# Two 16-head attentions: row maxima from bfloat16 products over all keys of a tile, scores of all four row groups into four banks

## The chip, the cores and the metric

The kernel runs on one core of a Trainium2 chip as one program. The metric is the device time of one execution in microseconds, the median of three runs. TensorE's clock has two levels here, 2.4 GHz (a granted clock of 1.00 in the rows) and 1.2 GHz (0.50).

## The reference

The reference is a stack of eight sublayers over eight sequences of 512 tokens and 128 features: each adds the normed output of an attention or a feed-forward part to the stream. Two of the eight are attentions with 16 heads, and only these are touched. The strict one has heads of 8, and masked scores count as zero, not as minus infinity, so that a softmax row also holds the masked keys:

```python
att = jnp.einsum('bhqe,bhke->bhqk', q, k) / jnp.sqrt(jnp.float32(he))
mask = jnp.tril(jnp.ones((c, c), dtype=att.dtype), k=-1)
att = jax.nn.softmax(att * mask, axis=-1)
out = jnp.einsum('bhqk,bhke->bhqe', att, v)
```

The other has heads of 4, rotated queries and keys and the usual causal mask (`jnp.where(causal, scores, -jnp.inf)`). A softmax may subtract any number near a row's maximum: the quotient is the same.

## The kernel before

Sequences go in pairs. A loop of three rounds and a copy of its body (names with `_last`) run all eight sublayers for one pair each, so each of the two attentions runs four times. In the trace the strict one's tensors are `l2a_*` (function `l2_attn`), the other's `l2r_*` (`l2_ffn_attention`). Both use the class `Attention16`.

Heads lie four to a row group: 32 partitions of the four that TensorE can feed with separate small products at once. `q_head` holds four copies of the queries, each with one head of every group left and the others zero; `k_head` the keys. A query tile is 128 queries of one sequence, in the order 0, 1, 3, 2 of the tile's place in its sequence, for both sequences: eight tiles `n`. Tile `j` needs `j + 1` blocks of 128 keys, so there are 20 steps `(n, kt)`, and every step has two halves (row groups 0 and 1, then 2 and 3).

For a tile, first the row maxima of all 16 heads are found. TensorE writes scores with queries on the partitions into a ring of four banks (`pe_max_piece`, L1951: fp32 products of one head and one block of keys; a mask product comes first, L1940, where a bank holds several heads), and DVE reduces them: L2155 for tiles with one or two key blocks, L2152, a reduction with the mask added, for the longer ones. What DVE reduces at a time is a unit; `PER_BANK` says how many heads one has. DVE negates the maxima (L2160, `shift`), TensorE transposes them (`pe_shift`, L2039), ScalarE copies them to SBUF (L2228), and SyncE writes them with four DMAs as one more row of every head into `q_head` (`sync`, L2278), so that the scores come out with the maximum subtracted.

The scores proper have keys on the partitions (`pe_scores`, L1982, fp32). ScalarE takes the exp of a bank of four heads (L2260, `P`), and TensorE multiplies it with values (`pe_values`, L2031), two halves later (`PV_LAG`). GpSimd zeroes what the mask excludes in a tile's last block (`pool_masks`). At a tile's end ScalarE copies the sums (L2246), TensorE transposes them (`pe_token`, L2046), DVE divides (`dve_finish`, L2176 to L2189), and TensorE and ScalarE turn the output (`pe_turn`, L2053; L2237). The strict attention also needs sums of the values over masked keys (`pe_suffix`, L2065; copied at L2223).

The order of everything on TensorE is a static list by halves. `spread_maxima` gives each half up to two units beside its scores, of the other two row groups, and two more behind the values where a tile is late; `turn_at` holds the small turns. A half waits for three score banks by

```python
if 2 * h + 1 >= self.BANKS:
    pe.wait_ge(s["p_ready"], 2 * h + 2 - self.BANKS)
```

and everything that passes through the ring of four banks claims them in that list's order.

Before the loop comes a prelude: projections, four copies of the keys by DVE (`dve_keys`, L2105) and of the queries by ScalarE (`act_queries`, L2214) for both sequences, the maxima of the first two tiles (`pe_first_max`), one shift, the values, a zeroing of the output bank, and six products into a score bank (`KICK`, L2080).

Of the kernel before, what the change touches and what calls it, by code (L numbers as in the profile page):

```python
# [1795 lines left out]
class Attention16:  # L1796
# [5 lines left out]
    SEMS = (" q_heads k_heads v_ready first_psum suffix_ready slot_psum max_ready shift_ready shiftT_ready shift_rows"  # L1802
            " e_ready s_ready p_ready p_masked pv_done sums_ready token_read o_norm oT_ready ")
    RING, BANKS, P_RING, PV_LAG, KICK = 4, 3, 8, 2, 6
# [3 lines left out]
    def __init__(self, nc, ctx, b, s, name, hd, strict):  # L1808
# [13 lines left out]
        self.q, self.k = sb("q_head", [128, PAIR, 4, S]), sb("k_head", [128, PAIR, 4 if strict else 1, S])  # L1822
        self.vh = sb("v_head", [128, PAIR, NT, H16, self.W])
# [13 lines left out]
        self.s_bank = [bank(f"score{i}") for i in range(self.BANKS)]  # L1837
# [5 lines left out]
    def count(self):  # L1843
# [3 lines left out]
        self.halves = 2 * len(self.steps)  # L1847
        self.token_read = "token_read" if self.strict else "o_norm"
        self.seq = [(n, g, 0) for n in range(2) for g in range(4)]
        self.beside, self.extra = [[] for _ in range(self.halves)], [[] for _ in range(self.halves)]  # L1850
        self.turn_at = [[] for _ in range(self.halves + 8)]
# [3 lines left out]
        if self.strict:  # L1855
            for i, h in enumerate((2, 4, 5)):
                self.turn_at[h].append(("suffix", i, "suffix_ready", i + 1))
        for n in range(len(self.tiles)):
            last = 2 * self.first[n + 1] - 1 + self.PV_LAG
            self.turn_at[last + 1].append(("token", n, self.token_read, n + 1))  # L1860
            self.turn_at[last + 3].append(("oT", n, "oT_ready", n + 1))
        self.slot, self.freed = {}, []
        for i in range(4):
            self.place("max", i, "max_ready", i + 1)
# [3 lines left out]
        for h in range(len(self.turn_at)):  # L1868
            if h < self.halves:
                for i in self.beside[h] + self.extra[h]:  # L1870
                    self.place("max", i, "max_ready", i + 1)
            for turn in self.turn_at[h]:
                self.place(*turn)

    def spread_maxima(self):

        left, due = [], {}
        for n in range(2, len(self.tiles)):
            due[n] = 2 * self.first[n] - (2 if n < 4 else 3)
            left += [(n, u, pair) for u in range(0, 4, self.PER_BANK[self.tiles[n][0]]) for pair in ((2, 3), (0, 1))]  # L1880
        for h in range(self.halves):
            late = max([sum(m <= n for m, _, _ in left) - (due[n] - h) for n in due if due[n] > h] + [0])
            wanted = tuple(g for g in range(4) if g not in self.groups(h))
            for into in (self.beside[h], self.extra[h])[0:2 if late > 0 else 1]:
                if not left:
                    break
                n = left[0][0]
                fits = [x for x in left if x[0] == n and x[2] == wanted]
                if into is self.beside[h] and not fits:
                    fits = [x for x in left if x[0] == n + 1 and x[2] == wanted]  # L1890
                n, u, pair = x = (fits or left)[0]
                left.remove(x)
                into += [len(self.seq), len(self.seq) + 1]
                self.seq += [(n, g, u) for g in pair]
                if not any(m == n for m, _, _ in left):
                    self.turn_at[h + 1].append(("shift", n, "shiftT_ready", n + 1))
# [5 lines left out]
    def groups(self, h):  # L1902
        return (0, 1) if h % 2 == 0 else (2, 3)

    def ended(self, h):

        h -= self.PV_LAG
        return self.steps[h // 2][0] if h > 0 and h % 2 and (h + 1) // 2 in self.first else None


# [12 lines left out]
    def first_bank(self, i):  # L1923

        return (*self.s_bank, self.o_bank)[i - 4]
# [17 lines left out]
    def pe_max_piece(self, pe, i, view, r, done):  # L1943

        n, g, u = self.seq[i]
        j, p = self.tiles[n]
        hb = self.PER_BANK[j]
        if r < hb * (j + 1):
            c, kt = r // (j + 1), r % (j + 1)
            rows, keys = slice(32 * g, 32 * g + 32), slice(kt * 128, (kt + 1) * 128)  # L1950
            ins = pe.matmul(view[:, c, keys], self.q[rows, p, u + c, j * 128:(j + 1) * 128],  # L1951
                            self.k[rows, p, self.key_copy(u + c), keys], start=hb == 1 and r == 0, stop=True,
                            skip_group_check=True)
            if r + 1 == hb * (j + 1):
                ins.then_inc(done, 1)

    def pe_first_max(self, pe, n):
# [3 lines left out]
        if n == 0:  # L1961
            views, done = [self.max_view(i, self.claim(pe, "max", i)) for i in units], s["slot_psum"]
        else:
            views, done = [self.max_view(i, self.first_bank(i)) for i in units], s["first_psum"]
        pe.wait_ge(s["q_heads"], n + 1)
        pe.wait_ge(s["k_heads"], n + 1)
        for i, view in zip(units, views):
            self.pe_max_mask(pe, i, view)
        for r in range(4):
            for i, view in zip(units, views):  # L1970
                self.pe_max_piece(pe, i, view, r, done)
# [1974 lines left out]
```

## Time and profile before

| | us |
|---|---|
| median of three runs | 3696.27 (3695.82 to 3705.57) |
| span of the profiled execution | 3714.3 |
| first exp to last pair of exps, `l2a`, first run | 96.6 |
| the same, `l2r` | 91.5 |

All durations come from the profiled execution. In the page each engine's busy time stands with its share of the span; a line's group gives its operation, its count, its busy time, the mean of one, and the idle time of its engine before it with what ended most of that. In a timeline a row has its start, its length, the engine, the line, and in brackets the idle time before it.

### The profile page before, as it was taken

The page shows a single profiled execution, that of the slowest core. Times are in us where ns is not written, and L with a number is a line of the kernel's source. Part 1 is how long each engine was busy: PE and PEld are TensorE (multiplying, and loading weights), DVE is VectorE, ACT ScalarE, POOL GpSimd, SP SyncE. Part 2 cuts the span into 40 slices and gives each one's busy share as a digit, 9 for nine tenths or more (in the row PEclk, how much of TensorE's full clock was granted, in tenths as well). Part 3 has the DMA queues.
Part 4 walks back from the last instruction along what each step waited for, and adds up shares of the span by engine and source line. Part 5 has one row for each costly group of instructions (what it writes and reads, how often), then busy time and mean ns, then how long its engine had stood idle before and what let it go on. Part 6 is the DMA issues. An engine that isn't in the chain of part 4 may idle for free. (4 is left out here: it accounts for less than half of the span.)

```text
span 3714.3 us, 89913 instructions
## 1 busy us (share of the span) xinstructions
PE 2972.4 (80%) x35888; PEld 2017.2 (54%) x35888; DVE 2362.2 (64%) x6687; ACT 1568.7 (42%) x3160; POOL 773.5 (21%) x823
## 2 busy tenths in 40 slices
PE   3768888689876788868986778876998688798996
PEld 2635556556554455556654445655655354475654
DVE  7575755665777466566677646646667776565457
ACT  4144534434344453534443544353444354344432
POOL 4121312121113121222111322132111122112101
PEclk8679999689987899969998889986999798999998
DMA  1011100000001100000000110000010101000000
GB/s 41 1 36 33 23 7 3 2 2 19 18 1 46 34 19 7 3 2 3 23 14 1 52 31 16 8 2 1 4 31 6 33 21 37 7 3 3 20 18 7
DMA packets 64209, 59.21 MB, mean 16 GB/s; under 512 B 16371, under 2 KB 53156, under 8 KB 63782
## 3 DMA queue, kind: packets, MB, share of 16 engines
q1 hardware_dynamic: 62550, 52.72, 5.2%
q8 instruction: 291, 4.77, 0.5%
q14 instruction: 136, 1.11, 0.1%
q10 hardware_dynamic: 1232, 0.61, 0.1%
HBM read 35.76 MB, written 2.10 MB: 10 GB/s over the span
## 5 line engine op out<-in xcount | busy, mean ns | idle before, releaser
L1333 POOL TENSOR_TENSOR l1t_ss<-l1t_ss,neghalf 128x16 f32<-128x16 f32 x48 | 182.4, 3799 | 333.2 <-DVE l1t_ss L1367 333.2
L256 ACT ACT_TABLE_LOAD x64 | 82.1, 1283 | 304.7 <-PEq L1677 106.5
L2260 ACT ACTIVATE l2r_P<-l2r_bank_score 128x512 f32<-128x512 f32 x240 | 130.3, 594 | 137.2 <-PE l2r_bank_score L1982 137.2
L2260 ACT ACTIVATE l2a_P<-l2a_bank_score 128x512 f32<-128x512 f32 x240 | 130.3, 594 | 131.5 <-PE l2a_bank_score L1982 131.5
L1544 PE MATMUL l1t_ring<-l1f_qkv,x_normT 128*128 128x512 f32 x288 | 162.5, 693 | 12.2 <-ACT x_normT L1238 12.2
L191 POOL TENSOR_TENSOR ln_y_rstd<-ln_var_eps,neghalf 128x4 f32<-128x4 f32 x52 | 52.8, 1015 | 546.5 <-DVE ln_var_eps L212 510.6
L2152 DVE CUSTOM_DVE_ANT_0 l2r_masked<-l2r_bank_ring,l2r_neg_wide 128x512 bf16<-128x512 f32 (+1 forms) x192 | 111.5, 622 | 57.5 <-PE l2r_bank_ring L1951 57.2
L2152 DVE CUSTOM_DVE_ANT_0 l2a_masked<-l2a_bank_ring,l2a_neg_wide 128x512 bf16<-128x512 f32 (+1 forms) x192 | 111.7, 622 | 56.0 <-PE l2a_bank_ring L1951 55.1
L1951 PE MATMUL l2r_bank_ring<-l2r_k_head,l2r_q_head 32*128 32x128 f32 x1824 | 131.6, 285 | 14.9 <-DVE l2r_m L2152 7.4
L1982 PE MATMUL l2a_bank_score<-l2a_q_head,l2a_k_head 32*128 32x128 f32 x1920 | 141.8, 285 | 1.8 <-DMA l2a_q_head<-l2a_shiftT 0.8
L1951 PE MATMUL l2a_bank_ring<-l2a_k_head,l2a_q_head 32*128 32x128 f32 x1824 | 133.1, 287 | 12.2 <-DVE l2a_m L2152 5.3
L1982 PE MATMUL l2r_bank_score<-l2r_q_head,l2r_k_head 32*128 32x128 f32 x1920 | 140.8, 284 | 2.0 <-DMA l2r_q_head<-l2r_shiftT 0.9
L1951 PEld LDWEIGHTS l2r_bank_ring<-l2r_k_head,l2r_q_head 32*128 32x128 f32 x1824 | 110.2, 188 | 43.5 <-ACT l2r_P L2260 22.5
L1951 PEld LDWEIGHTS l2a_bank_ring<-l2a_k_head,l2a_q_head 32*128 32x128 f32 x1824 | 110.5, 188 | 40.4 <-ACT l2a_P L2260 21.8
L3093 ACT ACTIVATE l2x_silu<-l2x_up 128x512 f32<-128x512 f32 x96 | 57.2, 596 | 174.9 <-PE l2x_up L3151 174.7
L1982 PEld LDWEIGHTS l2a_bank_score<-l2a_q_head,l2a_k_head 32*128 32x128 f32 x1920 | 118.8, 188 | 7.3 <-ACT l2a_P L2260 5.2
L1982 PEld LDWEIGHTS l2r_bank_score<-l2r_q_head,l2r_k_head 32*128 32x128 f32 x1920 | 118.3, 188 | 7.5 <-ACT l2r_P L2260 5.4
L2125 POOL TENSOR_SCALAR_AFFINE_SELECT l2a_P<-l2a_P 128x512 f32<-128x512 f32 x96 | 59.1, 639 | 289.4 <-ACT l2a_P L2260 289.4
L2125 POOL TENSOR_SCALAR_AFFINE_SELECT l2r_P<-l2r_P 128x512 f32<-128x512 f32 x96 | 58.8, 637 | 281.9 <-ACT l2r_P L2260 281.9
L3140 PEld LDWEIGHTS l2x_out<-l2x_w,l2x_hid 128*128 128x128 f32 x768 | 93.7, 194 | 18.7 <-issue 18.7
L3150 PE MATMUL l2x_up<-x_normT,l2x_w 128*128 128x512 f32 x192 | 100.2, 604 | 3.7 <-DVE l2x_hid L3031 3.7
L3151 PE MATMUL l2x_up<-x_normT,l2x_w 128*128 128x512 f32 x192 | 98.9, 597 | 0.0
(1197 smaller groups left out, 8454.5 us busy)
## 6 DMA issues: line engine op xcount, KB each, us to landing
l1t_v_low<-l1t_v SPq DMA_DIRECT2D x84, 130.0 KB, 2.3
l2x_w<-in_L_ffn_w SPq DMA_DIRECT2D x72, 128.0 KB, 2.3
l1f_qkv<-in_L_ffn_wqkv SPq DMA_DIRECT2D x6, 768.0 KB, 4.3
l1t_v_low_last<-l1t_v_last SPq DMA_DIRECT2D x28, 130.0 KB, 2.3
l1f_tables<-in_l_tables SPq DMA_DIRECT2D x6, 512.0 KB, 5.7
l2e_w_last<-in_L_ffn_w SPq DMA_DIRECT2D x24, 128.0 KB, 2.2
x_in<-in_L_attn_hidden_states SPq DMA_DIRECT2D x8, 256.0 KB, 3.0
out<-x_res SPq DMA_DIRECT2D x8, 256.0 KB, 2.6
```

The source lines that it names most:

```text
L256: act.activation(b.warm[:, column:column + 1], b.neghalf[:, 0:1], func)
L1333: pool.tensor_tensor(ss[:, n % 2], ss[:, n % 2], b.neghalf[:, 0:2 * H8], ALU.pow).then_inc(s["rn_ready"], 1)
L1544: pe.matmul(take(what, n)[:, :], hT[:, p, j * 128:(j + 1) * 128], lw.qkv[:, c * INNER:(c + 1) * INNER], start=True, stop=True)\
L1951: ins = pe.matmul(view[:, c, keys], self.q[rows, p, u + c, j * 128:(j + 1) * 128], self.k[rows, p, self.key_copy(u + c), keys], start=hb = ...
L1982: ins = pe.matmul(self.score_bank(h, g)[:, u * 128:(u + 1) * 128], self.k[rows, p, self.key_copy(u), keys], self.q[rows, p, u, queries], s ...
L2125: pool.affine_select(out=P, in_=P, compare_op=ALU.is_gt if self.strict else ALU.is_ge, fill=0.0, base=0, pattern=[[0, 4], [1, 128]], chann ...
L2152: ins = dve.tensor_tensor_reduce(self.masked[:, i % 4, 0:N], bank[:, 0, :], self.wide[:, S - N:], 1.0, MASKED, ALU.add, ALU.max, into)
L2260: act.activation(self.P[:, use % self.P_RING].rearrange("k h q -> k (h q)"), self.score_bank(h, g)[:, :], ACT.Exp, scale=self.scale).then_ ...
L3093: act.activation(silu[:, c, :], up1[c][:, :], ACT.Silu).then_inc(s["silu_ready"], 1)
L3140: last = pe.matmul(out[n % 2][:, j * D:(j + 1) * D], hid[:, p, c, j * 128:(j + 1) * 128], w2[:, e % RING, c * D:(c + 1) * D], start=c == 0 ...
L3150: pe.matmul(up1[c][:, :], w1[:, e % RING, c * 128:(c + 1) * 128], b.xT[:, p, :], start=True, stop=True)
L3151: pe.matmul(up3[c][:, :], w3[:, e % RING, c * 128:(c + 1) * 128], b.xT[:, p, :], start=True, stop=True).then_inc(s["up_ready"], 1)
```

## The change

The row maxima are computed from bfloat16 copies of queries and keys, `q_bf` (eight copies by GpSimd, `pool_round`) and `k_bf` (by DVE), with one product per head over all keys of the tile. Scores stay fp32, but a step is no longer halved: the products of all four row groups run together into four banks, after all four exps of the step before. Maxima no longer stand beside the scores; each step has up to three parts of them, ahead of, between and behind the values of the step before. The ring has three banks in place of four. Shift, suffix, token and oT turns come right behind the scores on TensorE, and between the second and third exp on ScalarE. In the strict attention's prelude DVE finds the first four maxima before it makes the second sequence's keys. `self.units` holds for each step the three parts: 8 units at step 0, 6 at steps 1 to 4, 5 at steps 5 to 13, 3 at step 14 and none after. The diff, cut:

```diff
-    RING, BANKS, P_RING, PV_LAG, KICK = 4, 3, 8, 2, 6
+    RING, P_RING, KICK, AHEAD = 3, 8, 6, 5
...
+        self.q_bf, self.k_bf = sb("q_bf", [128, PAIR, 4, S], BF16), sb("k_bf", [128, PAIR, S], BF16)
...
+        self.s_bank = [bank(f"score{i}") for i in range(4)]
...
+            for i in range(3):
+                self.turn_at[i + 1].append(("suffix", i, "suffix_ready", i + 1))
         for n in range(len(self.tiles)):
+            ended = self.first[n + 1]
+            self.turn_at[ended + 1].append(("token", n, self.token_read, n + 1))
+            self.turn_at[ended + 2].append(("oT", n, "oT_ready", n + 1))
...
+        left = [(n, g, u) for n in range(2, len(self.tiles))
+                for u in range(0, 4, self.PER_BANK[self.tiles[n][0]]) for g in range(4)]
+        due = [self.first[n] - 2 for n in range(len(self.tiles))]
+        for k in range(len(self.steps)):
+            late = [-(-sum(m <= n for m, _, _ in left) // (due[n] + 1 - k)) for n in range(2, len(due)) if due[n] >= k]
+            count = min(len(left), max(late + [self.AHEAD]))
+            ends = (min(2, count), min(2, count) + (count - min(2, count) + 1) // 2, count)
+            for c in range(count):
+                part = next(i for i in range(3) if c < ends[i])
                 n = left[0][0]
+                self.units[k][part].append(len(self.seq))
+                self.seq.append(left.pop(0))
                 if not any(m == n for m, _, _ in left):
+                    self.turn_at[k + 1].append(("shift", n, "shiftT_ready", n + 1))
...
+    def pe_max_head(self, pe, i, view, c, done):
 
         n, g, u = self.seq[i]
         j, p = self.tiles[n]
+        hb, rows = self.PER_BANK[j], slice(32 * g, 32 * g + 32)
+        if c < hb:
+            ins = pe.matmul(view[:, c, :], self.q_bf[rows, p, u + c, j * 128:(j + 1) * 128],
+                            self.k_bf[rows, p, 0:(j + 1) * 128], start=hb == 1, stop=True, skip_group_check=True)
+            if c + 1 == hb:
                 ins.then_inc(done, 1)
...
+        views = [self.max_view(i, self.claim(pe, "max", i) if i < self.RING else self.first_bank(i)) for i in units]
+        pe.wait_ge(s["q_rounded"], 4 * (n + 1))
+        pe.wait_ge(s["k_rounded"], n + 1)
+        if n:
+            pe.wait_ge(s["k_heads"], PAIR)
...
+    def pe_maxima(self, pe, units):
+
+        while units:
+            some = units[0:2] if self.PER_BANK[self.tiles[self.seq[units[0]][0]][0]] > 1 else units[0:1]
+            units = units[len(some):]
+            views = [self.max_view(i, self.claim(pe, "max", i)) for i in some]
+            for i, view in zip(some, views):
+                self.pe_max_mask(pe, i, view)
+            for c in range(2):
+                for i, view in zip(some, views):
+                    self.pe_max_head(pe, i, view, c, self.s["slot_psum"])
+
+    def pe_scores(self, pe, k):
+
+        s, (n, kt) = self.s, self.steps[k]
         j, p = self.tiles[n]
         keys, queries = slice(kt * 128, (kt + 1) * 128), slice(j * 128, (j + 1) * 128)
+        if kt == 0:
...
+        if k:
+            pe.wait_ge(s["p_ready"], 4 * k)
+        for u in range(4):
+            for g in range(4):
+                rows = slice(32 * g, 32 * g + 32)
+                ins = pe.matmul(self.s_bank[g][:, u * 128:(u + 1) * 128], self.k[rows, p, self.key_copy(u), keys],
+                                self.q[rows, p, u, queries], start=u == 0, stop=True, skip_group_check=True)
+                if u == 3:
+                    ins.then_inc(s["s_ready"], 1)
...
+            units = self.units[k] if k < len(self.steps) else ([], [], [])
+            if k < len(self.steps):
+                self.pe_scores(pe, k)
+            for kind, key, _, _ in self.turn_at[k]:
+                turn[kind](pe, key)
+            self.pe_maxima(pe, units[0])
+            if 0 < k <= len(self.steps):
+                self.pe_values(pe, k - 1, (0, 1))
+            self.pe_maxima(pe, units[1])
+            if 0 < k <= len(self.steps):
+                self.pe_values(pe, k - 1, (2, 3))
+            self.pe_maxima(pe, units[2])
+            if k == len(self.steps):
+                pe.wait_ge(s["p_ready"], 4 * k)
                 project(pe, 0, self.ORDER)
...
+    def pool_round(self, pool):
+
+        for p in range(PAIR):
+            for u in range(4):
+                pool.wait_ge(self.s["q_heads"], 4 * p + u + 1)
+                pool.tensor_copy(self.q_bf[:, p, u, :], self.q[:, p, u, :]).then_inc(self.s["q_rounded"], 1)
...
-        self.dve_max(dve, range(8))
+        self.dve_max(dve, range(4, 8))
...
+            for kind, n, _, _ in self.turn_at[k]:
                 if kind == "token" and n + 1 < len(self.tiles):
                     self.dve_finish(dve, step, n)
+            for part in self.units[k] if k < len(self.steps) else ():
+                self.dve_max(dve, part)
...
+                self.act_exp(act, k, (0, 1))
+            for kind, key, _, _ in self.turn_at[k]:
+                if kind in turn:
+                    turn[kind](act, key)
+            if k < len(self.steps):
+                self.act_exp(act, k, (2, 3))
+            n = self.ended(k)
             if n is not None:
                 self.act_sums(act, n)
...
-        x_ps, k_ps, q_ps = at.ring[0:2], (at.ring[2], at.s_bank[0]), (at.ring[3], at.s_bank[1])
+        x_ps, k_ps, q_ps = at.ring[0:2], (at.s_bank[2], at.s_bank[0]), (at.s_bank[3], at.s_bank[1])
...
-                at.dve_keys(dve, p, k_ps[p][:, :], w["head"], w["bk"])
+                dve.tensor_scalar(at.k_bf[:, p, :], k_ps[p][:, :], w["bk_all"][:, 0:1], None, ALU.add)\
+                    .then_inc(s["k_rounded"], 1)
+            at.dve_keys(dve, 0, k_ps[0][:, :], w["head"], w["bk"])
+            at.dve_max(dve, range(4))
+            at.dve_keys(dve, 1, k_ps[1][:, :], w["head"], w["bk"])
...
+                dve.tensor_copy(at.k_bf[:, p, :], at.k[:, p, 0, :]).then_inc(s["k_rounded"], 1)
                 dve.wait_ge(s["q_rotated"], p + 1)
+            at.dve_max(dve, range(4))
             at.dve_first(dve, LATENT)
```

## Rows read from the trace of the kernel before

**Rows 1.** The page's part 1: busy us, share of the span and instructions by engine

```profile
PE 2972.4 (80%) x35888; PEld 2017.2 (54%) x35888; DVE 2362.2 (64%) x6687; ACT 1568.7 (42%) x3160; POOL 773.5 (21%) x823
```

**Rows 2.** The page's costliest groups: DVE's masked reductions and TensorE's maxima of l2a

```profile
L2152 DVE CUSTOM_DVE_ANT_0 l2a_masked<-l2a_bank_ring,l2a_neg_wide 128x512 bf16<-128x512 f32 (+1 forms) x192 | 111.7, 622 | 56.0 <-PE l2a_bank_ring L1951 55.1
L1951 PE MATMUL l2a_bank_ring<-l2a_k_head,l2a_q_head 32*128 32x128 f32 x1824 | 133.1, 287 | 12.2 <-DVE l2a_m L2152 5.3
```

**Rows 3.** Windows of l2a's loop: length, busy (count) by engine, clock, DMA share, GB/s

```profile
533.36:573.81 40.45, 37.94 (x701) 30.72 (x704) 27.20 (x72) 15.81 (x36) 7.36 (x12) 0.96 0.01 3
573.81:632.30 58.49, 55.52 (x1244) 42.43 (x1236) 28.88 (x107) 36.08 (x75) 11.53 (x19) 1.00 0.02 4
```

**Rows 4.** ScalarE's timeline, exps of l2a's first run

```profile
534.63 1.08 ACT L2260 ACTIVATE l2a_P<-l2a_bank_score 128x512 f32<-128x512 f32 x2 [7.01 <-PE l2a_bank_score L1982]
...
573.81 1.09 ACT L2260 ACTIVATE l2a_P<-l2a_bank_score 128x512 f32<-128x512 f32 x2 [1.45 <-PE l2a_bank_score L1982]
...
590.02 1.09 ACT L2260 ACTIVATE l2a_P<-l2a_bank_score 128x512 f32<-128x512 f32 x2 [0.77 <-PE l2a_bank_score L1982]
591.87 1.09 ACT L2260 ACTIVATE l2a_P<-l2a_bank_score 128x512 f32<-128x512 f32 x2 [0.77 <-PE l2a_bank_score L1982]
...
631.21 1.08 ACT L2260 ACTIVATE l2a_P<-l2a_bank_score 128x512 f32<-128x512 f32 x2 [0.65 <-PE l2a_bank_score L1982]
```

**Rows 5.** ScalarE's timeline, exps of l2r's first run

```profile
792.65 1.08 ACT L2260 ACTIVATE l2r_P<-l2r_bank_score 128x512 f32<-128x512 f32 x2 [6.74 <-PE l2r_bank_score L1982]
...
826.75 1.09 ACT L2260 ACTIVATE l2r_P<-l2r_bank_score 128x512 f32<-128x512 f32 x2 [0.35 <-PE l2r_bank_score L1982]
...
884.10 1.08 ACT L2260 ACTIVATE l2r_P<-l2r_bank_score 128x512 f32<-128x512 f32 x2 [0.64 <-PE l2r_bank_score L1982]
```

**Rows 6.** TensorE's timeline, one half of l2a in the later regime

```profile
590.67 0.38 PE L1951 MATMUL l2a_bank_ring<-l2a_k_head,l2a_q_head 32*128 32x128 f32 x2
590.68 0.38 PE L1982 MATMUL l2a_bank_score<-l2a_q_head,l2a_k_head 32*128 32x128 f32 x2
...
591.34 0.50 PE L1982 MATMUL l2a_bank_score<-l2a_q_head,l2a_k_head 32*128 32x128 f32 x6
591.77 0.62 PE L2031 MATMUL l2a_bank_o<-l2a_P,l2a_v_head 128*9 128x128 f32 x16
```

**Rows 7.** ScalarE's shift copy, then SyncE's DMAs of its rows (timelines)

```profile
543.45 0.27 ACT L2228 ACTIVATE l2a_shiftT<-l2a_bank_ring 16x128 f32<-16x128 f32 x1 [1.03 <-PE l2a_bank_ring L2039]
543.74 2.12 SPq L2278 DMA_DIRECT2D l2a_q_head<-l2a_shiftT  x4
```

**Rows 8.** SyncE's waits from 543 to 549: us in total, times, longest

```profile
SPq L2275 <- DMA l2a_q_head<-l2a_shiftT: 1.0, 1, 1.0
```

**Rows 9.** DVE's timeline: a pair of reductions, a finish

```profile
548.69 1.29 DVE L2155 TENSOR_REDUCE l2a_m<-l2a_bank_ring 128x2 f32<-128x512 f32 x2 [0.69 <-PE l2a_bank_ring L1951]
...
553.79 0.30 DVE L2181 TENSOR_TENSOR l2a_acc<-l2a_acc,l2a_bank_ring 128x144 f32<-128x144 f32 x1 [0.89 <-PE l2a_bank_ring L2046]
```

**Rows 10.** ScalarE's timeline, the first suffix copy of l2a

```profile
545.41 0.41 ACT L2223 ACTIVATE l2a_suffix<-l2a_bank_ring 128x288 f32<-128x288 f32 x1 [1.59 <-PE l2a_bank_ring L2065]
```

**Rows 11.** The prelude of l2a, timeline of all engines

```profile
516.22 0.29 POOL L2114 CAST l2a_neg_wide<-neg_row_gt 128x128 f32<-128x128 bf16 x1
...
518.25 2.96 DVE L2105 TENSOR_SCALAR l2a_k_head<-l2a_bank_ring,l2a_head,l2a_bk 128x512 f32<-128x512 f32 x4 [1.95 <-PE l2a_bank_ring L2346]
...
524.11 2.48 DVE L2155 TENSOR_REDUCE l2a_m<-l2a_bank_ring 128x4 f32<-128x512 f32 x4
524.62 0.33 PEld L1940 LDWEIGHTS l2a_bank_score<-neg_row_gt,ident_bf 128*128 128x128 bf16 x3 [0.72 <-ACT l2a_q_head L2214]
```

**Rows 12.** Windows of 5 us in earlier stages, columns as above

```profile
470.00:475.00 5.00, 2.80 (x22) 2.20 (x20) 0.64 (x3) 2.20 (x4) 0.00 (x0) 1.00 0.02 7
505.00:510.00 5.00, 0.00 (x0) 0.00 (x0) 4.69 (x24) 0.00 (x0) 2.22 (x3) 0.87 0.00 0
510.00:515.00 5.00, 3.63 (x9) 1.35 (x10) 4.30 (x25) 2.13 (x4) 1.91 (x4) 0.50 0.17 50
```

More of the change, by code:

```diff
@@ L1846, in count @@
         self.first = [self.steps.index((n, 0)) for n in range(len(self.tiles))] + [len(self.steps)]
-        self.halves = 2 * len(self.steps)
         self.token_read = "token_read" if self.strict else "o_norm"
         self.seq = [(n, g, 0) for n in range(2) for g in range(4)]
-        self.beside, self.extra = [[] for _ in range(self.halves)], [[] for _ in range(self.halves)]
-        self.turn_at = [[] for _ in range(self.halves + 8)]
+        self.units = [([], [], []) for _ in self.steps]
+        self.turn_at = [[] for _ in range(len(self.steps) + 3)]
         self.turn_at[0].append(("shift", 1, "shiftT_ready", 2))
@@ L1867, in count @@
             self.place("v", p, "v_ready", p + 2)
-        for h in range(len(self.turn_at)):
-            if h < self.halves:
-                for i in self.beside[h] + self.extra[h]:
+        for k in range(len(self.turn_at)):
+            for turn in self.turn_at[k]:
+                self.place(*turn)
+            for part in self.units[k] if k < len(self.steps) else ():
+                for i in part:
                     self.place("max", i, "max_ready", i + 1)
-            for turn in self.turn_at[h]:
-                self.place(*turn)
@@ L1875, in spread_maxima @@
     def spread_maxima(self):
[L1877 to L1886, printed above, removed]
-                n = left[0][0]
[L1888 to L1894, printed above, removed]
+        left = [(n, g, u) for n in range(2, len(self.tiles))
+                for u in range(0, 4, self.PER_BANK[self.tiles[n][0]]) for g in range(4)]
@@ L1900, in place, with ended @@
         self.freed.append((sem, value))
[L1902 to L1908, printed above, removed]
+    def ended(self, k):
+        return self.steps[k - 1][0] if k and k in self.first else None
     def bank_of(self, kind, key):
@@ L1991, in pe_filler, with pe_values @@
                       start=True, stop=True)
[L1993 to L2021 removed]
+    def pe_values(self, pe, k, groups):
+        s, (n, kt) = self.s, self.steps[k]
         p = self.tiles[n][1]
[L2023 removed]
+        if kt == 0 and n and groups[0] == 0:
             pe.wait_ge(s["sums_ready"], n)
[L2025 removed]
+        for g in groups:
             if kt == self.tiles[n][0]:
@@ L2197, in dve @@
     def dve(self, dve, step):
-        for h in range(len(self.turn_at)):
-            if h < self.halves:
-                self.dve_max(dve, self.beside[h] + self.extra[h])
-            for kind, n, _, _ in self.turn_at[h]:
+        for k in range(len(self.turn_at)):
+            for kind, n, _, _ in self.turn_at[k]:
                 if kind == "token" and n + 1 < len(self.tiles):
                     self.dve_finish(dve, step, n)
+            for part in self.units[k] if k < len(self.steps) else ():
+                self.dve_max(dve, part)
     def act_queries(self, act, p, src, head, bias=None):
@@ L2311, in _ @@
             at.pool_counts(pool)
+            at.pool_round(pool)
             at.pool_masks(pool)
```

122 lines of the change are left out of this document (27 added, 95 removed).

## The prediction

> **What bounds the kernel now.** I read the engines' share of the span first [rows 1]: TensorE is busy for 80% of it, with no other engine near. That is the mean of eight layers, and the change touches two stages that run four times each: the strict attention (`l2a_*`) and the one behind it (`l2r_*`). So next the costliest lines [rows 2]: the exact maxima are 1824 records of 32-row fp32 products in three runs of l2a, and DVE's reductions wait 55 us for them. Then the windows of one run [rows 3]. The loop has two regimes: to the end of its fifth step (40.45 us) TensorE is 94% busy at a mean clock of 0.96; afterwards (58.49 us) it is 95% busy at 1.00.
>
> ScalarE's timeline gives the steps' lengths [rows 4]. From the first exp to the pair that starts step 5 it is 573.81 − 534.63 = 39.2 us for five steps, and to the last pair 96.6 us; l2r takes 34.1 and 91.5 us [rows 5]. In the later regime a half step (two exps) comes every 591.87 − 590.02 = 1.85 us. It is a closed chain: scores begin at 590.68, their exp at 591.87 (1.19 us), and 0.66 us after an exp began the next scores do [rows 4, 6]. Each half has scores of two row groups beside maxima of the other two; the last of them starts some 0.9 us after the first (591.34 + 0.50 − 0.28) [rows 6].
>
> **The change, step by step. The steady chain.** Scores of all four row groups take the place of two of scores and two of maxima: the same four streams, so again 0.9 us. A step then has one chain instead of two: 1.85 + three more exps at the 0.49 us that the second of a pair adds (x2 take 1.08 us with 0.59 each [rows 4]) = 3.33 us, against 3.71. All four exps must end before the next scores, so what stands between them on ScalarE joins the chain: the shift copies (0.27 and, overlapped, 0.20 [rows 7]: 0.35 us in l2a, 0.17 in l2r), the oT copy 0.25. These were beside TensorE's work before.
>
> Steps 5 to 19: 15 x 3.33 = 50.0; the sums run beside the next scores and cost nothing (0.6 us on ScalarE if scores were shorter); two shift copies (two more lie in the waits below) and four oT copies, 1.7 in l2a and 1.3 in l2r. A new wait: a tile's shift turn now comes only one step ahead of its first scores. From shift (DVE 0.17, TensorE 0.28) by the ScalarE copy (0.27) and the DMA that writes the rows into `q_head` (2.12 from issue to end of its four; SP then waited about 1 us more for the landing) [rows 7, 8], the scores come some 5.6 us after the step began, 2.25 us behind the chain, at steps 5 and 9; behind the waiting scores TensorE's whole stream stands. 4.5 us; zero if maxima end early, 6 if the copy falls behind the first two exps. Token steps hold the ring's three banks while DVE finishes: 2.4 in l2a, 1.3 in l2r. That is 58.6 and 57.1 us from the scores of step 5 to the end of the last exps; before it was 57.4 from exp to exp, with 1.2 of scores ahead and 1.1 of exps behind: 59.7 each [rows 4, 5].
>
> **The early steps.** Here the order is set by TensorE, ring and DVE by turns. The maxima need one bf16 product per head in place of two to eight fp32 ones, so DVE's reductions should set the pace: 32 units in five steps (8, 6, 6, 6, 6), 16 of them at 1.29/2 = 0.645 us [rows 9] and 16 at 0.62 [rows 2], 20.2 us. To each step I add what TensorE must do before DVE can have its first bank. Step 0: 8 x 0.645 + 1.2 (scores, mask) = 6.4. Step 1: 6 x 0.645 + 0.9 scores + 1.95 suffix products in l2a (sixteen products; ScalarE sat 1.59 us for their last [rows 10]) + 1.1 finish (four DVE operations of 0.25 to 0.30 [rows 9]) = 7.85. Step 2: 3.7 + 1.95 + 1.1 = 6.75. Step 3: 3.7 + 1.95 + 1.45 (finish and shift) = 7.1. Step 4: 3.7 + 0.6 = 4.3. Sum 32.4 against 39.2. l2r without the suffix: 6.4, 6.0, 5.0, 5.6, 4.0 = 27.0 against 34.1. Bounds: the five chains alone are 16.7 us, DVE alone 20.2; and if three ring banks cost as much as the cheaper maxima give, 39.2 and 34.1. The middle is the sum of rows that are sure to be in series, so I take it. The loop: −6.8 − 1.1 = −7.9 in l2a, −7.1 − 2.6 = −9.7 in l2r.
>
> **The prelude.** In l2a DVE's order changes: two bf16 key copies, keys of sequence 0, maxima 0 to 3, keys of sequence 1. Keys began at 518.25; each block of four takes 2.96, the four maxima 2.48 [rows 11]. 518.3 + 2 x 0.74 (a keys operation's length) gives 520.7 with the wait for the second product, keys 0 to 523.7, first maxima to 526.8, keys 1 to 529.8. The second `pe_first_max` now waits for that last one (`k_heads` 2) where its masks began at 524.62 [rows 11]: values, zeroing and KICK queue behind it on TensorE, and the loop starts 5.2 us later, less 0.3 for shorter maxima: +4.9. TensorE stands idle for 5 us meanwhile. Elsewhere an idle stretch of 5 us was followed by one at a granted clock of 0.50, that is 1.2 GHz [rows 12]; the prelude's remaining 3 us of products would then take up to 3 us longer. I take 1.6, +6.5 (4.9 to 8).
>
> In l2r DVE's order is as it was; GpSimd's eight rounding copies lie behind the q copies. A 128x128 conversion took 0.29 us on it [rows 11], so one of four times the size has bounds of 0.29 and 1.16; only the last of each sequence is on the path, and key rounding adds about 0.45 to DVE: +1.2 (0.5 to 3). The eight copies stand ahead of `pool_masks` on GpSimd's queue, which is needed steps later: nothing, as GpSimd is busy for a fifth of these windows [rows 3]. The tail: four exps' masks and the values come before the projections, +0.5 each.
>
> **The clock in the loop.** In l2a's early window the clock of 0.96 over 40.45 us means 3.2 us at 0.50 [rows 3], so one such drop costs at most 1.6 us of 2.4 GHz work. TensorE's work becomes thinner: fp32 maxima go, and a step of 3.33 us holds 0.9 of scores, 1.2 of values (two times 0.62 [rows 6]) and the maxima. One more such drop per attention: +1 to 1.5.
>
> **Sum.** l2a: −7.9 + 6.5 + 0.5 + 1.2 = +0.3 us. l2r: −9.7 + 1.2 + 0.5 + 1.2 = −6.8. Four of each: −26 us. The profiled execution's span of 3714.3 us becomes 3688; it lies 18.0 us above the runs' median of 3696.27, so I put the difference on the median: 3670.
>
> **The rivals.** A: the thin stream loses the clock (slower). Its place is the later steps: TensorE's busy share falls from 95% [rows 3] to some 65%. A step at 1.2 GHz has its scores' 0.9 us doubled, with part of the values: +1.0. The gain of 26 us is gone at 26/8 = 3.3 such steps per attention; eight of the twenty make 3670 + 64 = 3734. For it: clock drops already occur here [rows 3] and a 5 us gap brings 0.50 [rows 12]. Against it: a stretch with TensorE 56% busy kept 1.00 [rows 12].
>
> The Trainium skill, page "TensorE: Matmul & The Clock Gate", section "A second HAM failure mode: psum-queue depth-cycling", says that small idle times between groups of matmuls, repeated as banks are cycled, make the clock swing between its two levels. By that rule the time is rival A's; the 56% stretch did not show it, and no row of before shows groups with a wait after each.
>
> B: three ring banks instead of four hold the maxima up, and the early gain is halved or lost: 4 x (6.8 + 7.1) = 56 us, so 3698 or 3726. For it: even with four banks TensorE sat 5.3 us in three runs of l2a before its maxima until DVE had read a bank [rows 2]. Against it: before the maxima DVE sat ten times as long for TensorE [rows 2]. C: the shift rows are in time, −4.5 in each of eight attentions: 3634. D: scores into four banks don't run together, 0.9 becomes 1.8 in 20 steps of 8 attentions: 3814. Against it, four groups run together now [rows 6].
>
> **How the numbers follow.** About 0.3%, 11 us, is what a measurement of this kernel can tell from none. Forecast 0.45, A 0.20, B 0.14, C 0.15, D 0.03, others 0.03. Faster: most of the forecast and C, 0.56. Same: the forecast's slow end and half of B, 0.17. Slower: A, D, the rest of B, 0.27. Range 3630 (C) to 3734 (A's eight steps).
>
> **What would show it.** Right: exp starts 3.3 us apart from step to step after step 14; steps 0 to 4 in 32 and 27 us; a TensorE idle gap of 5 us in l2a before the second maxima; steps 5 and 9 near 5.6 us with scores waiting for `shiftT` rows. Wrong: a granted clock of 0.50 through several steps (A); early steps as long as before with TensorE waiting for `m` (B); 16 score products that take 1.8 us (D).

## The result, and the profile after

The changed kernel took 3724.64 us (median of four runs, 3720.35 to 3731.26) beside 3700.92 for the kernel before on the same chip: a ratio of 1.0061, with a 95% interval of 1.0042 to 1.0080. It is slower by 0.6%, where a gain of 0.7% was forecast. The profiled execution's span is 3729.6 us, 15.3 more than before's; the medians differ by 23.7, because before's profiled execution lay 13 us above its median and after's 5. What follows accounts for the 15.3.

Cut at the first and last rows of each stage and at the first and last exp of each loop, the two profiles compare like this (mean of the four runs of each attention, us; the first row of a stage is its first operation on DVE or ScalarE that is not the norm's):

| | prelude | loop | tail | stage |
|---|---|---|---|---|
| `l2a` before | 18.2 | 97.0 | 12.5 | 127.7 |
| `l2a` after | 28.1 | 90.4 | 14.2 | 132.7 |
| `l2r` before | 25.7 | 92.6 | 6.5 | 124.8 |
| `l2r` after | 30.0 | 86.7 | 6.2 | 122.9 |

So the loops did get shorter, by 50.2 us in all, and the preludes and tails gave back 62.7. Stages with the same code account for the other 2.8 us; their sum lay anywhere between 2693 and 2712 us in the profiles of this study.

The windows of the kernel after, in the columns of [rows 3], for the first run of each attention (l2a's prelude, its steps 0 to 4, its steps 5 to 19, l2r's prelude, l2r's loop) and for the second run of l2a's loop:

```profile
516.50:544.75 28.25, 20.62 (x113) 9.61 (x114) 13.95 (x22) 7.04 (x14) 4.98 (x9) 0.70 0.00 0
544.75:575.23 30.48, 26.45 (x405) 17.33 (x404) 22.03 (x57) 14.76 (x35) 7.46 (x12) 1.00 0.02 4
575.23:633.10 57.87, 47.49 (x1022) 31.20 (x1021) 33.47 (x122) 34.98 (x77) 11.38 (x19) 0.97 0.01 3
770.40:799.97 29.57, 25.50 (x134) 12.46 (x133) 18.62 (x46) 12.51 (x27) 10.96 (x15) 0.80 0.00 1
799.97:884.86 84.89, 70.28 (x1386) 43.57 (x1385) 50.89 (x164) 47.30 (x101) 18.50 (x31) 0.96 0.01 3
...
1456.19:1550.86 94.67, 80.90 (x1426) 53.49 (x1425) 55.76 (x178) 49.73 (x111) 18.84 (x31) 0.89 0.01 3
```

The column to read is the clock, the third from the right. Before, l2a's prelude ran at 1.00, l2r's at 0.91; after, at 0.70 and 0.80 (0.72 in l2r's last two runs). A mean of 0.70 over 28.25 us is 17 us at 0.50. And two loops with the same instructions, 88.35 us in the first run and 94.67 in the second, differ in the clock, 0.98 over the whole first loop against 0.89.

Where l2a's prelude lost it stands in its timeline:

```profile
520.70 2.96 DVE L2089 TENSOR_SCALAR l2a_k_head<-l2a_bank_score,l2a_head,l2a_bk 128x512 f32<-128x512 f32 x4
...
526.69 2.96 DVE L2089 TENSOR_SCALAR l2a_k_head<-l2a_bank_score,l2a_head,l2a_bk 128x512 f32<-128x512 f32 x4
529.80 1.86 PE L1928 MATMUL l2a_bank_score<-neg_row_gt,ident_bf 128*128 128x512 bf16 x4 [5.74 <-DVE l2a_k_head L2089]
...
532.46 2.07 PE L2345 MATMUL l2a_bank_ring<-l2a_bv,ones 1*128 1x512 f32 x2
...
541.01 2.62 PE L2053 MATMUL l2a_bank_score<-neg_row_gt,ident_bf 128*128 128x512 bf16 x6
```

The second group of first masks (L1928) started at 529.80, 5.2 us later than in [rows 11], after an idle time of 5.74 us that DVE's late keys ended. Everything behind it took nearly twice as long as it had: the bias products 2.07 us where before's prelude has 1.12, the six KICK products 2.62 (1.47 before). That is the other part of the 10 us, and e2 below shows that it is the larger one.

### The profile page after: what moved, and what is told of

Same layout as the page of the kernel before. It is cut to its first block and busy times, and to the rows that moved or that the text cites. A ratio compares the mean times of both kernels' runs of the same rounds, so it can differ in the third digit from the quotient of the medians.

```text
span 3729.6 us, 81602 instructions
## 1 busy us (share of the span) xinstructions
PE 2894.8 (78%) x31792; PEld 1859.0 (50%) x31792; DVE 2368.8 (64%) x6703; ACT 1549.6 (42%) x3160; POOL 814.9 (22%) x887
## 3 DMA queue, kind: packets, MB, share of 16 engines
q14 instruction: 138, 1.13, 0.1%
## 5 line engine op out<-in xcount | busy, mean ns | idle before, releaser
L1981 PE MATMUL l2r_bank_score<-l2r_q_head,l2r_k_head 32*128 32x128 f32 x1920 | 82.2, 307 | 25.8 <-DMA l2r_q_head<-l2r_shiftT 12.9
L3029 DVE TENSOR_TENSOR l2x_hid<-l2x_silu,l2x_up 128x512 f32<-128x512 f32 x96 | 65.7, 684 | 46.1 <-ACT l2x_silu L3091 42.7
L3138 PE MATMUL l2x_out<-l2x_w,l2x_hid 128*128 128x128 f32 x768 | 94.5, 278 | 0.0
L1981 PE MATMUL l2a_bank_score<-l2a_q_head,l2a_k_head 32*128 32x128 f32 x1920 | 77.6, 293 | 19.2 <-ACT l2a_P L2256 13.1
L1544 PEld LDWEIGHTS l1t_ring<-l1f_qkv,x_normT 128*128 128x128 f32 x288 | 58.1, 223 | 66.7 <-issue 57.3
L1981 PEld LDWEIGHTS l2r_bank_score<-l2r_q_head,l2r_k_head 32*128 32x128 f32 x1920 | 70.3, 210 | 36.1 <-DMA l2r_q_head<-l2r_shiftT 15.6
L1553 PE MATMUL l1t_ring<-ident,l1t_rot 128*128 128x128 f32 x384 | 58.7, 302 | 35.7 <-DVE l1t_rot L1375 35.7
L1333 POOL TENSOR_TENSOR l1t_ss_last<-l1t_ss_last,neghalf 128x16 f32<-128x16 f32 x16 | 60.8, 3798 | 113.9 <-DVE l1t_ss_last L1367 113.9
```

The costliest lines, as they stand in the source:

```text
L1333: pool.tensor_tensor(ss[:, n % 2], ss[:, n % 2], b.neghalf[:, 0:2 * H8], ALU.pow).then_inc(s["rn_ready"], 1)
L1544: pe.matmul(take(what, n)[:, :], hT[:, p, j * 128:(j + 1) * 128], lw.qkv[:, c * INNER:(c + 1) * INNER], start=True, stop=True)\
L1553: last = pe.transpose(bank[:, i * 128:(i + 1) * 128], rot[:, n % 2, c, i * 128:(i + 1) * 128], b.ident[:])
L1981: ins = pe.matmul(self.s_bank[g][:, u * 128:(u + 1) * 128], self.k[rows, p, self.key_copy(u), keys], self.q[rows, p, u, queries], start=u ...
L3029: dve.tensor_tensor(hid[:, experts[n][1], c, :], silu[:, c, :], up3[c][:, :], ALU.mult).then_inc(s["hid_ready"], 1)
L3138: last = pe.matmul(out[n % 2][:, j * D:(j + 1) * D], hid[:, p, c, j * 128:(j + 1) * 128], w2[:, e % RING, c * D:(c + 1) * D], start=c == 0 ...
```

## Experiments

All were timed beside the kernel before on the same chip; ratios are to it.

**e1, keys first.** In `l2_attn` DVE makes both key blocks before the maxima.

```diff
             at.dve_keys(dve, 0, k_ps[0][:, :], w["head"], w["bk"])
-            at.dve_max(dve, range(4))
             at.dve_keys(dve, 1, k_ps[1][:, :], w["head"], w["bk"])
+            at.dve_max(dve, range(4))
```

> The changed kernel with one edit: in the strict attention DVE makes the keys of both sequences before it looks for the first four maxima (in the changed kernel the maxima stood between). Theory 1 (the prelude's order costs twice: the second group of masks waits for the late keys, and the 5.7 us in which TensorE is idle bring the clock to 0.50 for the rest of the prelude): the keys end at about 526.7 in place of 529.7, TensorE's idle time shrinks from 5.7 to below 3 us, the clock stays at 1.00, and l2a's prelude, 28.2 us from its first row to its first exp (18.1 before), falls to 18.5 to 21; four of them give 30 to 38 us back: about 3690, faster than the kernel before by 0.2 to 0.4%. Theory 2 (the prelude is late because GpSimd's rounding and the bf16 maxima are late, whatever DVE's order): the prelude stays within 2 us of 28.2 and the time within 8 us of the changed kernel's 3725. Theory 3 (only the wait, not the clock): 5 us of the 10 come back, 3705.

Measured: 3707.92 us, ratio 1.0001 (0.9978 to 1.0023), l2a's prelude 25.0 us. The idle time shrank as expected, the clock did not stay. Windows of that prelude, the wait and what follows it:

```profile
520.00:522.76 2.76, 0.15 (x12) 0.03 (x1) 2.76 (x5) 0.73 (x2) 1.30 (x3) 0.85 0.00 0
522.76:535.20 12.44, 12.24 (x45) 5.93 (x46) 6.45 (x12) 0.37 (x2) 0.00 (x0) 0.50 0.00 1
```

After 2.6 us of waiting TensorE was at 0.50 for 12 us, though busy in them all the time. The order mattered, and less than theory 1 had it, because a shorter wait brought the same drop.

**e2, the wait filled.** DVE's order stays; TensorE is kept busy in the wait.

```diff
             self.pe_first_max(pe, n)
+            if n == 0 and self.strict:
+                self.pe_filler(pe, self.s_bank[3], 24)
```

> The changed kernel with 24 mask products that nothing reads (128x512, into a score bank that is free then) on TensorE between the first and the second group of first maxima of the strict attention; the wait for the keys stays. It separates the two halves of the prelude's loss. Theory 1: the wait itself costs 5 us and the clock another 5; with TensorE busy through the wait the clock stays at 1.00 and the prelude falls from 28.2 to about 23.2 us, four times 5 us: 3705. If the clock falls for another reason than the idle time (rival), the prelude stays at 28.2 and the time at 3725. If the filler delays the maxima, the prelude is longer than 28.2.

Measured: 3709.21 us, ratio 0.9989 (0.9973 to 1.0004), prelude 22.0 us, at 1.00 throughout:

```profile
519.80:541.80 22.00, 19.66 (x137) 9.41 (x138) 13.86 (x22) 7.06 (x13) 5.00 (x9) 1.00 0.00 1
```

With the wait in place and the clock kept the prelude lost 3.8 us against before, so of the 10 us the clock cost 6.1 and the wait 3.8.

**e3, maxima due earlier.** This asks about steps 5 and 9, which last 5.9 and 5.6 us in l2a's first run of the kernel after. Its timeline has the scores that end each of the two steps, the first of tiles 4 and 5, with their wait in brackets:

```profile
579.96 1.17 PE L1981 MATMUL l2a_bank_score<-l2a_q_head,l2a_k_head 32*128 32x128 f32 x32
...
596.92 1.17 PE L1981 MATMUL l2a_bank_score<-l2a_q_head,l2a_k_head 32*128 32x128 f32 x32 [2.02 <-DMA l2a_q_head<-l2a_shiftT]
```

At step 9 they waited 2.0 us for the shift rows, in all eight loops. At step 5 they did so only in l2r (0.9 to 1.7 us); in l2a they follow the last maxima without an idle time, and TensorE's waits in that step were for DVE, 0.86 and 0.72 us. The rows, issued from 576.77 to 578.89, landed about 1.0 us later, at that same time, so the step has two causes there.

```diff
-        due = [self.first[n] - 2 for n in range(len(self.tiles))]
+        due = [self.first[n] - (2 if n < 4 else 3) for n in range(len(self.tiles))]
```

> The changed kernel with the maxima of tiles 4 to 7 due one step earlier (8, 8, 8, 8, 5 units in the first five steps in place of 8, 6, 6, 6, 6), so that a tile's shift turn has two steps before its first scores in place of one. Theory 1 (steps 5 and 9 are long because the scores wait for the shift rows, which also costs the clock): no step waits for the rows; steps 5 and 9 fall from 5.9 and 5.6 us to 3.4 to 3.9, the drop of the clock after them goes; the early steps take 2 to 4 us more, as DVE has six more units there; 1 to 4 us in each attention, 3693 to 3717. Rival (these steps are long because DVE and the ring are, not the rows): the steps stay above 5 us and the time within 8 us of 3725 or above it, as the early steps grow.

Measured: 3735.63 us, ratio 1.0065 (1.0040 to 1.0090). No gain; in parts both theories hold. The two stretches of l2a's loop, split at 577.0, 0.6 us ahead of step 5's first exp:

```profile
535.22:577.00 41.78, 36.71 (x410) 23.90 (x410) 26.26 (x70) 14.98 (x36) 7.38 (x12) 0.77 0.01 3
577.00:631.40 54.40, 45.92 (x1024) 31.10 (x1020) 28.77 (x108) 34.54 (x75) 11.35 (x19) 0.99 0.01 3
```

From step 5's first exp the late steps took 53.8 us in place of 57.87. Step 9 fell to 3.4 us: there the rows were the cause. Step 5 fell to 4.8 in l2a, still 1.4 above the chain, so the rows are not all of it. The early steps grew from 30.5 to 42.4, at a clock of 0.77. In l2r, where there is no suffix, the loops fell from 86.7 to 84.1 us.

**e4, the maxima's half of the change alone.** The kernel before with `q_bf`, `k_bf`, the rounding, and this in its `pe_max_piece`; its halves, three score banks and ring of four stay:

```diff
-        if r < hb * (j + 1):
-            c, kt = r // (j + 1), r % (j + 1)
...
+        if r < hb:
+            ins = pe.matmul(view[:, r, :], self.q_bf[rows, p, u + r, j * 128:(j + 1) * 128],
+                            self.k_bf[rows, p, 0:(j + 1) * 128], start=hb == 1, stop=True, skip_group_check=True)
```

> The kernel before with the other half of the change alone: row maxima from bfloat16 copies, one product over all keys, rounding as in the changed kernel; steps stay in halves with three score banks and a ring of four, both key blocks of the strict attention's prelude come before the maxima. Theory 1 (the gain of the early steps comes from the cheaper maxima; scores of four row groups bring little after step 5 and a chain with no slack that loses the clock when it waits): the early five steps fall from 39.2 to 30 to 33 us (l2a) and from 34.1 to 27 to 29 (l2r), the later ones stay at 58.5, the prelude is 1 to 3 us longer: 4 us saved per attention, about 3665. Rival (the early gain comes from the four-bank scores): the early steps stay within 2 us of before, and the time is 3700 to 3715.

Measured: 4076.24 us, ratio 1.0963 (1.0910 to 1.1016). Steps 0 to 4 took 33.7 us in l2a, against 39.2 before, nearly what theory 1 had (in l2r 31.8 and, at 0.50 throughout, 42.1, where it had 27 to 29); the rest neither theory had, loops of 127 to 137 us:

```profile
566.00:584.00 18.00, 17.87 (x201) 13.01 (x197) 8.31 (x29) 7.81 (x15) 2.45 (x4) 0.53 0.01 2
...
600.00:664.00 64.00, 64.00 (x679) 47.26 (x679) 14.95 (x58) 24.28 (x50) 6.82 (x12) 0.50 0.01 2
```

The clock fell at 567 us and did not come back while the loop lasted, with TensorE 100% busy. The kernel before had a drop near there (35 us after the first exp, here 32), and was at 1.00 again 3.4 us later.

**e11, two row groups at a time.** The changed kernel, its sixteen score products in another order (it was run last and bears on e4):

```diff
-        for u in range(4):
-            for g in range(4):
+        for u, g in [(u, g + two) for two in (0, 2) for u in range(4) for g in range(2)]:
```

> The changed kernel with one edit: a step's sixteen score products come in another order, the eight of row groups 0 and 1 first, then the eight of groups 2 and 3, so that two row groups are fed at a time in place of four. It asks why the kernel with bfloat16 maxima beside halves stayed at 1.2 GHz, with TensorE busy all the time, from its sixth step to the loop's end, while the kernel before came back to 2.4 GHz within 4 us. Theory 1 (what it lacked is that four row groups run together): after its first drop the clock stays at 0.50 for tens of us here too, and the loops last 110 us or more: above 3900. Rival (the cause lies elsewhere in that kernel): the clock comes back as in the changed kernel; scores take 1.8 us in place of 0.9, of which the first two exps hide some, 0.3 to 0.9 us in each of 160 steps: 3770 to 3870.

Measured: 3890.52 us in one run (before 3694.39), loops of 102 to 121 us. l2a's loop before, in and after its long drop:

```profile
587.00:601.00 14.00, 11.87 (x210) 7.76 (x208) 10.23 (x39) 6.61 (x16) 2.43 (x4) 1.00 0.01 2
601.00:637.00 36.00, 36.00 (x429) 24.57 (x431) 14.78 (x57) 14.63 (x31) 2.39 (x4) 0.53 0.01 2
637.00:650.00 13.00, 11.83 (x274) 9.71 (x270) 0.85 (x3) 9.07 (x19) 3.94 (x7) 1.00 0.01 3
```

The order alone kept the clock at 0.50 for 34 us (in l2r's loops the longest drops were 24 to 116 us), where the changed kernel's drops in the loops lasted 3 to 10. The time is 10 us short of theory 1's figure, and six of the eight loops are short of its 110. In l2a the clock also came back by itself once the maxima had ended, in two of l2r's loops before that, which nothing here explains. At 1.00 the order has a price of its own: the sixteen products took 1.72 us in place of 1.17. The last steps (last row), where TensorE waits for ScalarE, still last 3.3 to 3.5 us, but steps 2 to 8 of l2a, all at 1.00, were 0.4 to 0.6 us longer than in the changed kernel, except step 5. By an estimate from these steps that is some 25 us in eight loops; most of the 4.7% that e11 lost against the changed kernel is the clock's.

**e8, the scores' half alone.** The changed kernel with `self.q` and `self.k` in `pe_max_head` in place of the copies.

> The changed kernel with its maxima from the fp32 queries and keys again, still one product per head over all keys, in the same places; the copies are made and not read. It shows whether scores of four row groups pay without the bfloat16 maxima. Theory 1: a maximum product of 512 keys takes some 0.9 us of TensorE alone in place of 0.22, five of them 4.5 us in a step that lasted 3.3 to 4: steps 5 to 13 grow to 6 to 7 us, 25 us per attention, about 200 us in all, 3900 to 3960. If fp32 and bfloat16 cost nearly the same in these places (rival: DVE sets the pace of these steps), within 30 us of the changed kernel.

Measured: 4008.24 us in one run; l2a's loops 121.7 us. Steps 5 to 9 took 5.3 to 7.2 us (two such products on end 1.42 us, less than the 0.9 each that I had reckoned), and l2r's first loop was at 0.50 for 143 of its 162 us, with TensorE busy without a break:

```profile
828.90:972.30 143.40, 143.40 (x1152) 76.03 (x1151) 50.73 (x158) 33.94 (x73) 12.02 (x20) 0.50 0.01 2
```

So the clock can stay down for that long with the scores of four row groups together, too. Together with e4: each half of the change alone costs 8 to 10%, both together 0.6.

**e5, the shift turn at the end of its step.** Tiles 4 to 7; `turn_end` is walked behind the third part of the maxima on TensorE and behind the fourth exp on ScalarE.

```diff
-                    self.turn_at[k + 1].append(("shift", n, "shiftT_ready", n + 1))
+                    (self.turn_end[k] if n >= 4 else self.turn_at[k + 1]).append(("shift", n, "shiftT_ready", n + 1))
```

> The changed kernel with the shift turns of tiles 4 to 7 moved from behind the next step's scores to the end of the step that has the tile's last maxima, on TensorE and ScalarE (ahead of the sums); the maxima keep their steps. The rows of steps 5 and 9 then have one whole step to land. Theory 1 (steps 5 and 9 wait for the rows, and the wait also brings the clock to 0.50): steps 5 and 9 fall from 5.9 and 5.6 us to 3.4 to 4.2, no drop of the clock follows them, the early steps stay as they are (30 and 26 to 28 us): 4 to 6 us in each attention, 32 to 48 us in all, against the changed kernel's ratio of 1.006 a ratio of 0.994 to 0.998. Rival (in the run with the maxima due earlier the early steps grew by 4 to 12 us for the six more units, so that waits only move): steps 4 and 8 grow by as much as 5 and 9 lose, ratio 1.004 to 1.008.

Measured: 3706.81 us, ratio 1.0017 (0.9999 to 1.0035). The gain is half of what theory 1 had. Step 9 fell to 3.6 us and no drop follows it, but for tile 4 the wait moved: step 4 grew from 3.8 to 6.1 to 7.2 us and step 5 is still 4.9 to 6.6 in l2a, 4.0 to 5.3 in l2r.

**e6, both preludes mended.** e1, 12 filler products behind the first group of maxima in l2a, 8 in l2r, there behind a wait for the keys. **e7** is e5 and e6.

> The changed kernel with both preludes mended and nothing else: in the strict attention both key blocks before the maxima, and 12 mask products that nothing reads in the 2.6 us that TensorE still waits; in the other attention 8 such products between the two groups of first maxima. Theory 1 (a wait of even 2.6 us is followed by 1.2 GHz for the rest of the prelude: with the keys first alone it stayed at 25 us, with the filler alone at 22): l2a's prelude 18.5 to 20 us (28.2 in the changed kernel, 18.1 before), l2r's 27.5 to 29 (29.5 to 30.5): 36 to 46 us, ratio 0.994 to 0.997. Rival (the second group of maxima, DVE's later work or the values set the prelude's end): 22 us or more remain.

> The two edits of the last two kernels together (preludes mended, shift turns at the end of their step). If the losses are separate the gains add: 68 to 94 us below the changed kernel, ratio 0.980 to 0.988 to the kernel before, about 3640. If the clock's drops only move to another place when one cause is taken away (rival), the sum is less than three quarters of the two gains: 0.99 or more.

Measured: e6 3693.36 us, ratio 0.9978 (0.9962 to 0.9995), with preludes of 21.7 to 23.3 and 25.4 to 27.3 us; e7 3682.57, ratio 0.9948 (0.9926 to 0.9971). Against the changed kernel's ratio, e5 gains 0.44%, e6 0.83, e7 1.13: the gains nearly add, but each is smaller than forecast. l2a's prelude shows why:

```profile
529.63 0.27 PE L2012 MATMUL l2a_bank_ring<-ident,l2a_shift 128*16 128x128 f32 x1 [1.24 <-DVE l2a_shift L2149]
...
530.88 1.16 PE L2352 MATMUL l2a_bank_ring<-l2a_wv,x_normT 128*128 128x128 f32 x8
...
533.02 2.08 PE L2352 MATMUL l2a_bank_ring<-l2a_wv,x_normT 128*128 128x128 f32 x8
```

One more wait of 1.24 us, for DVE's first shift, and 3.4 us later the values' products take 2.08 us in place of 1.16. Whether that wait is the cause is what e9 asks.

**e9, values first.** e7 with the first sequence's values ahead of that shift in both preludes, and with tile 4's turn where the changed kernel has it. **e10** is e9 with three filler products after each pair of maxima in step 0.

```diff
-        self.pe_shift(pe, 0)
         for p in range(PAIR):
             values(p, self.claim(pe, "v", p)).then_inc(s["slot_psum"], 1)
+            if p == 0:
+                self.pe_shift(pe, 0)
```

> The last but one kernel (preludes mended, shift turns at the end of their step) with two further edits. In both preludes the values of sequence 0 stand ahead of the first shift on TensorE, where 1.2 us of waiting for DVE's shift were left and the clock fell 3 us later: l2a's prelude falls from 21.7 to 23.3 us to 19 to 20.5. And tile 4 keeps its shift turn behind the scores of step 5, since the move lengthened step 4 by 2.3 to 3.3 us and shortened step 5 by 1 at most; tiles 5 to 7 keep the moved turn: 1 to 2 us in each attention. Theory 1 (waits of TensorE, each with the clock behind it): 20 to 28 us below that kernel, ratio 0.987 to 0.990 to the kernel before. Rival (the clock falls wherever the stream is thin, so that another place loses it): no better than 0.993.

> The same with mask products that nothing reads in step 0 (three after each pair of maxima, into the output bank, which is zeroed once more afterwards), where TensorE waits 0.9 us at a time for the ring. The clock fell in step 1 or at its start in seven of eight attentions. Theory 1 (it falls because of step 0's waits): the drop after step 0 goes, 1 to 2 us in each attention, 8 to 16 us below the kernel without it. Rival (the fillers only delay, the drop comes from the half-clock stretch ahead of the loop or comes one step later): no gain, or up to 8 us lost.

Measured: e9 3644.27 us, ratio 0.9852 (0.9832 to 0.9872); e10 3636.17, ratio 0.9811 (0.9790 to 0.9832). Both beat both kernels; e9 gains more over e7 than was forecast. The prelude and the loop of l2a in e9, then the loop's two parts in e10:

```profile
512.00:530.57 18.57, 16.69 (x125) 8.06 (x126) 13.67 (x22) 6.99 (x14) 4.92 (x9) 1.00 0.00 0
530.57:617.10 86.53, 75.18 (x1426) 49.51 (x1425) 55.07 (x178) 49.95 (x111) 18.81 (x31) 0.98 0.01 3
```

```profile
525.33:556.00 30.67, 28.32 (x415) 18.02 (x414) 21.91 (x55) 14.74 (x34) 7.44 (x12) 1.00 0.01 3
556.00:611.50 55.50, 47.25 (x1026) 30.96 (x1022) 33.25 (x124) 35.26 (x77) 11.24 (x19) 1.00 0.01 3
```

With the work of the changed kernel and the 1.24 us wait gone, l2a's prelude stays at 1.00 and is back at 18.6 us, its stage at 117.4 (127.7 before). The expectation of e10 counted seven attentions that lose the clock; in e7's trace there are six, and they lose it in step 0. e10's fillers took that drop away in all four loops of l2a and in the two of l2r that had it in e9, and its ratio is lower by 0.4%; but l2a's loops are only 0.2 us shorter and l2r's 1.2, with preludes 1.1 longer. That is about 1.5 us in all, of 5.7 between the two profiles' spans; the rest lies in stages with the same code. So theory 1 is right on the drop and not shown on the gain.

## Why the prediction was wrong

**Right.** The steady chain: steps 15 to 18 last 3.3 to 3.5 us, 3.33 was worked out. The early steps: 30.5 us in l2a's first run, 26.1 in an l2r run without a drop (32.4 and 27.0 predicted); rival B did not happen. Step 9: 5.6 us for 5.6, and by its wait, e3 and e5 it is the shift rows. Step 5's 5.9 in l2a is luck in part: DVE's maxima and the rows were ready at the same time, and with the rows a whole step earlier it still lasted 4.8 (e3). l2a's loops: 6.6 us shorter, for a predicted 7.9 less 1.2 for the clock; there too errors cancel, as the first run's early steps were 1.9 us shorter than summed, and the clock was at 0.50 for 3.4 to 20.5 us of a loop, where the sum added 3. Rival D did not happen: with four row groups 1.17 us from the first score to the end of the last.

**The step that failed is the price of a wait on TensorE.** "TensorE stands idle for 5 us meanwhile" was there, and so was the row of 0.50 behind such a gap [rows 12]; I took 1.6 us for it, 3 at most, where 6.1 were lost (e2), because I had 3 us of products behind the gap and let the clock come back in the middle of them. In e2 at 1.00 the second masks began at 533.12 and the first scores at 540.61, so 7.5 us of TensorE's work stood there; in the kernel after the clock stayed at 0.50 from the gap to the first scores, and the same work took 13.8 us (529.80 to 543.56). The wait itself cost 3.8 us where 4.9 were taken. l2a: 9.9 us in place of 6.5, four times 3.4.

**In l2r's prelude the clock was left out.** I took 1.2 us with a bound of 3; it was 4.3. The second masks wait for GpSimd's last cast (eight at 0.73 us, inside the bounds of 0.29 and 1.16; a key rounding took 0.72 where 0.45 was taken, from no row), TensorE is idle for 3.3 us, and the prelude's clock falls from 0.91 to 0.80 in the first run. e6 brings 3.5 us of it back with fillers. Four times 3.1.

**In the loops one drop of 3 us per attention was too few for l2r.** l2r's four loops had two or three drops each, of up to 10 us, and gained 5.9 us in place of 8.5. Four times 2.6. The tails make up the rest: l2a's lost 1.7 us where 0.5 was taken (the same work took 11.9 to 15.4 us in the changed kernel and its variants), l2r's gained 0.3. These four terms, 13.6 + 12.4 + 10.4 + 1.6 (tails of both), are the 38 us between the predicted −26 and the +12 of the two stages.

**Rival A had the right cause and the wrong place.** It put the loss in the late steps, whose stream is thin: from step 11 on they ran at 1.00 in all eight loops, in l2a's first with TensorE 72% busy from 620 to 630. The loss is behind waits: the preludes' and, in the loops, DVE's maxima in step 0 and the shift rows at steps 5 and 9; the drop in step 5 of l2a's second loop follows DVE's waits of 0.9 and 0.7 us there. The page of the Trainium skill that I set against the change ("TensorE: Matmul & The Clock Gate", section "A second HAM failure mode: psum-queue depth-cycling") puts the swing down to small idle times between groups of products; step 0, with gaps of 0.9 us between its groups of maxima, agrees with it in part: the clock fell there in five of eight loops, and e10's fillers took that drop away, but three loops with the same gaps kept it. The late steps 14 to 18, with a gap of 0.6 to 1.15 us in each, do not: they never lost it.

## What to carry to other kernels

When a change puts a wait on TensorE, price the wait and then everything behind it at 1.2 GHz until the stream has visibly come back, not for the length of the gap: in the changed kernel's preludes and loops every wait of 1.5 to 5.7 us was followed, within 6 us of its start, by 3 to 17 us at half speed. A wait of that length does not do so by itself: l2a's prelude in e9 keeps one of 1.84 us and stays at 1.00, and what decides is not shown. Filling a wait with products that nothing reads told the wait's own cost from the clock's in one run; fillers, useful products moved into waits and earlier shift turns together turned a loss of 0.6% into a gain of 1.9%. Two halves of a change can each lose 8 to 10% alone and belong together all the same.

## What the runs showed of the hardware

With score products that feed two row groups at a time TensorE stayed at 0.50 after a drop for 34 us in e11's l2a, busy without a break; with four row groups fed together it came back within 3 to 10 us in the changed kernel's loops. Yet two groups at a time also came back after 7 us (e11's step 0 in l2a), and four together stayed down for 143 us beside fp32 maxima (e8), so the scores' order is not all that counts; that it explains e4, whose halves score two groups, is not shown. At 1.00 both orders kept it: e11 ran steps 2 to 8 of l2a at 1.00. What makes the difference the runs do not say. And a clock of 0.50 nearly doubles the matrix products and leaves DVE and ScalarE as they are: four reductions took 2.48 us and two exps 1.08 to 1.09 at both levels.
